# One table for x and states, attributes turned during the sort, and 1152 rows instead of one for nodes without an edge

**Trace summary.** One profiled execution on the slowest core, in us unless ns is written; L12 is line 12 of the kernel. 1 busy time (PEld: TensorE's weight loads), 2 busy tenths in 40 slices (PEclk: granted clock), 3 DMA queues, 4 the chain that ended last, 5 costly groups with the idle time before them and its releaser, 6 DMA issues. The chain is left out here.

```text
span 6110.9 us, 85515 instructions
## 1 busy us (share of the span) xinstructions
PE 4083.9 (67%) x15111; PEld 2121.7 (35%) x15111; DVE 4738.5 (78%) x9072; ACT 3268.7 (53%) x5658; POOL 4313.4 (71%) x4877
## 2 busy tenths in 40 slices
PE   0102566655599997999977777775999677777700
PEld 0000222222244443666643333332444344444400
DVE  6887999999699997667756666665999676666689
ACT  1112555555477776888877777775776333333200
POOL 6777777777666664656547777776887577777763
PEclk9999955555699998999988888887999878888855
DMA  3442333323466666999944444442333233333388
GB/s 111 134 154 78 87 87 87 87 83 86 103 171 173 172 172 138 188 185 197 194 120 123 126 125 122 126 121 77 95 95 95 58 70 70 70 69 69 81 328 333
DMA packets 949963, 773.07 MB, mean 127 GB/s; under 512 B 661199, under 2 KB 727708, under 8 KB 945875
## 3 DMA queue, kind: packets, MB, share of 16 engines
q1 hardware_dynamic: 817197, 613.52, 34.4%
q0 software_dynamic: 125504, 131.83, 12.9%
q10 hardware_dynamic: 7174, 26.80, 1.1%
HBM read 472.43 MB, written 310.28 MB: 128 GB/s over the span
## 5 line engine op out<-in xcount | busy, mean ns | idle before, releaser
L224 ACT ACT_TABLE_LOAD x511 | 655.6, 1283 | 79.2 <-PEq L337 27.4
L1008 POOL DMA_INDIRECT l_rows<-x,l_num x392 | 444.4, 1134 | 150.0 <-issue 92.9
L1044 POOL DMA_INDIRECT m<-l2s_out,l2s_snum x392 | 396.3, 1011 | 135.8 <-issue 88.6
L1008 POOL DMA_INDIRECT l_rows<-eo,l_num x392 | 387.8, 989 | 146.8 <-issue 96.0
L1008 POOL DMA_INDIRECT l3a_rows<-m,l3a_num x392 | 411.3, 1049 | 106.2 <-issue 89.9
L1044 POOL DMA_INDIRECT xg<-l3b_out,l3b_snum x392 | 395.1, 1008 | 113.0 <-issue 89.7
L1044 POOL DMA_INDIRECT x<-l_out,l_snum x392 | 392.4, 1001 | 107.0 <-issue 91.5
L1248 POOL DMA_INDIRECT pre_src_rows<-in_x,all_idx_src x376 | 379.4, 1009 | 123.2 <-issue 123.2
L1008 POOL DMA_INDIRECT l_rows<-in_x,l_num x392 | 387.5, 988 | 106.6 <-issue 92.6
L1008 POOL DMA_INDIRECT l3b_rows<-g_rows,l3b_num x392 | 387.2, 988 | 106.2 <-issue 91.2
L1008 POOL DMA_INDIRECT l2s_rows<-vc_rows,l2s_num x392 | 383.3, 978 | 106.2 <-issue 93.4
(11 more groups left out here) (419 smaller groups left out, 13636.9 us busy)
## 6 DMA issues: line engine op xcount, KB each, us to landing
l_far<-far_d SPq DMA_DIRECT2D x196, 256.0 KB, 3.5
xg<-l2s_bg_row SPq DMA_DIRECT2D x97, 512.0 KB
dl_xin<-xg SPq DMA_DIRECT2D x31, 1600.0 KB, 10.7
l2s_bg_x<-x SPq DMA_DIRECT2D x97, 260.0 KB, 2.9
x<-ts_row SPq DMA_DIRECT2D x31, 812.5 KB
l_keep<-keep_d SPq DMA_DIRECT2D x196, 128.0 KB, 7.0
xs<-l_xT SPq DMA_DIRECT2D x98, 256.0 KB
hs<-l_hT SPq DMA_DIRECT2D x98, 256.0 KB
```

Of the source, the lines that this page charges most:

```text
L224: act.add_instruction(mybir.InstLoadActFuncSet(name=nc.get_next_instruction_name(), ins=[], outs=[], act_func_set_id=which))
L1008: pool.indirect_dma_start(self.buf[k.q][:, j, at:at + w], None, table, bass.IndirectOffsetOnAxis(ap=self.num[k.q][:, m, j:j + 1], axis=0)) ...
L1044: pool.indirect_dma_start(self.table, bass.IndirectOffsetOnAxis(ap=self.num[k.q][:, j:j + 1], axis=0), self.out[k.q][:, j, 0:self.cols], N ...
```

**Starting point.**

- time, median of 3 runs: 6131.08 us (6127.27 to 6132.24)
- the profiled execution: 6112.65 us
- its span: 6110.9 us
- busy: VectorE, GpSimd, TensorE, ScalarE: 4738.5, 4313.4, 4083.9, 3268.7 us
- moved by DMA: 773.07 MB in 949,963 packets, 661,199 of them under 512 B

**Computes.**

```python
x = x + gat(h, edge_index)                  # softmax over the edges of a destination
x = x + gatv2(h, edge_index, edge_attr_16)  # 4 heads, batch norm over all nodes, gelu
#   g = leaky_relu(xl[src] + xr[dst] + edge_attr @ W_e); logits = einsum('ehc,hc->eh', g, att)
#   alpha = exp(logits - amax[dst]) / (sum + 1e-16); out = segment_sum(xl[src] * alpha, dst)
#   mean = out.mean(axis=0); var = out.var(axis=0); gelu((out - mean) * rsqrt(var + eps) * gamma + beta + x)
x = x + qkv_edges(h, edge_index, edge_attr_18)  # softmax over the edges of a source
#   qe = q[s]*scale + edge_attr @ q_rpe_w + q_rpe_b; ke = k[t] + ...; ve = v[t] + ...
#   compat = einsum('ehd,ehd->eh', qe, ke); attn = softmax by s; out = segment_sum(ve * attn, s)
x = x + gru(h, weights, src, dst, rel_type)     # two rounds, then a norm over all nodes
```

**Change tried.** Attributes of both kinds are loaded together during the sort, 512 edges at a time, turned on TensorE, copied by ScalarE after a level's payload, and stored in a table `eaT`, three blocks in four levels; the two stages load them turned. x and states of a chunk lie side by side in one table `xh`. Nodes without an edge point to 1041 of 1152 equal rows (`NONE`, 128 partitions of `NONE_ROWS` = 9) at the end of `eo1` and `g_rows`. In the second convolution the sums of the batch norm come from products of the rows with themselves (`Gram`), biases go in with the attributes' product through a row of ones, and three small operations move from VectorE to ScalarE or go. In the edge stage the transposed sums have two banks, one copy takes keys and values, and the attributes' four products come before the four others. 14 source gathers run earlier. The last stage's addition of the shift moves from GpSimd to VectorE.

```diff
+                    i = Attrs.at_level(n)
+                    if i is not None:
+                        attrs.copy_out(act, i)
...
+                    i = Attrs.at_level(m)
+                    if i is not None:
+                        attrs.turn(pe, c, i)
...
+    def climb_on(self, dve, k, score):
+        top, far = self.top[k.u], self.far[k.u]
+        dve.wait_ge(self.far_loaded[k.u], 16 * (k.t + 1))
+        return dve.tensor_tensor_scan(top[:, 1:CE + 1], far[:], score, FAR if k.start else self.top[1 - k.u][:, CE:CE + 1], ALU.add, ALU.max)
+    def carry_on(self, act, k):
+        return act.activation(self.top[k.u][:, 0:1], self.top[1 - k.u][:, CE:CE + 1], ACT.Copy)
+    def bottom_on(self, act, c):
+        _, den = self.halves()
+        return act.activation(self.rden[:], den[:, :, :, 0], ACT.Identity, bias=c.tiny[:, 0:1])
...
+class Gram(Stats):
+    def __init__(self, s):
+        super().__init__(s)
+        self.ones, self.sum, self.diag = s.sb("gram_ones", [D, P]), s.sb("gram_sum", [D, 1]), s.sb("gram_diag", [D, P])
+    def begin(self, pe, c):
+        pe.matmul(self.p[0:D, 0:D + 1], c.zero_rows[:, 0:D], c.ident[:, 0:D + 1], start=True, stop=False, skip_group_check=True)
+    def add(self, pe, rows, done):
+        for j in range(TPC):
+            ins = pe.matmul(self.p[0:D, 0:D + 1], rows[:, j, 0:D], rows[:, j, 0:D + 1], start=False, stop=False, skip_group_check=True)
+        ins.then_inc(done, 1)
+    def finish(self, pe, c):
+        pe.matmul(self.p[0:D, 0:D + 1], c.zero_rows[:, 0:D], c.ident[:, 0:D + 1], start=False, stop=True, skip_group_check=True
+                  ).then_inc(self.summed, 1)
+        pe.wait_ge(self.row_out, 1)
+        pe.matmul(self.p[:, 2 * P:3 * P], self.ones[:], self.diag[:], start=True, stop=True).then_inc(self.spread, 1)
+    def take_row(self, dve, step, c):
+        step(dve.memset(self.ones[:], 1.0))
+        step(dve.tensor_scalar(self.sum[:], self.p[0:D, D:D + 1], 1.0 / c.N, None, ALU.mult))
+        step(dve.tensor_scalar(self.diag[:, 0:D], c.ident[0:D, 0:D], self.sum[:, 0:1], None, ALU.mult))
+        step(dve.scalar_tensor_tensor(self.diag[:, D:P], self.p[0:D, 0:D], 1.0 / c.N, c.ident[0:D, 0:D], ALU.mult, ALU.mult))
 def edge_rows(table, k):
...
+        for i in range(3):
+            attrs.load(sp, c, i)
+        for n in range(2 * pieces + 8):
+            i = Attrs.at_level(n)
+            if i is not None:
+                attrs.load(sp, c, i + 3)
+                attrs.store(sp, i - 2)
+            elif n < 2 * pieces:
+                keep(n // 4)
+                fetch(n // 4 + 2)
+        attrs.done(sp)
...
-            pool.memset(s.row[u][:, :, 0:POS].bitcast(I32), c.NCH * CE).then_inc(s.no_pos, 1)
+            pool.iota(s.row[u][:, :, 0:POS].bitcast(I32), pattern=[[1, NR], [0, 1]], base=c.NCH * CE, channel_multiplier=NONE_ROWS - 1
+                      ).then_inc(s.no_pos, 1)
...
+        return None if n % 4 == 3 else n // 4 * 3 + n % 4
...
+    def load(self, sp, c, i):
+        if i >= self.total:
+            return
+        q, r = i % 4, i // 4
+        if i < 4:
+            sp.wait_ge(self.cleared, 8)
+        else:
+            sp.wait_ge(self.turned, i - 3)
+        tiles, rest = (TPC, 0) if i < self.total - 1 else ((c.E - i * CE) // P, (c.E - i * CE) % P)
+        for table, at, w in ((self.ea16, 1, 16), (self.ea18, AT18 + 1, 18)):
+            sp.dma_start(self.rows[q][:, 0:tiles, at:at + w],
+                         table[i * CE:i * CE + tiles * P, :].rearrange("(j p) f -> p j f", p=P)).then_inc(self.loaded[q], 16)
+            if rest:
+                sp.dma_start(self.rows[q][0:rest, tiles, at:at + w], table[i * CE + tiles * P:c.E, :]).then_inc(self.loaded[q], 16)
...
+    def store(self, sp, i):
+        if not 0 <= i < self.total:
+            return
+        q = i % 4
+        sp.wait_ge(self.copied, i + 1)
+        sp.dma_start(self.eaT[i * D:(i + 1) * D, :], self.T[q][:]).then_inc(self.T_saved[q], 16)
...
+    def turn(self, pe, c, i):
+        if i >= self.total:
+            return
+        q, u = i % 4, i % 2
+        if i >= 2:
+            pe.wait_ge(self.copied, i - 1)
+        pe.wait_ge(self.loaded[q], 32 * (i // 4 + 1) + (32 if i == self.total - 1 and c.E % P else 0))
+        for j in range(TPC):
+            ins = pe.transpose(self.p_T[u][:, j * P:(j + 1) * P], self.rows[q][:, j, :], c.ident[:])
+        ins.then_inc(self.turned, 1)
+    def copy_out(self, act, i):
+        if i >= self.total:
+            return
+        q, u = i % 4, i % 2
+        if i >= 4:
+            act.wait_ge(self.T_saved[q], 16 * (i // 4))
+        act.wait_ge(self.turned, i + 1)
+        act.activation(self.T[q][:], self.p_T[u][:], ACT.Copy).then_inc(self.copied, 1)
...
-        kept = Kept(s, 2 * D)
+        kept = Kept(s, D + 1)
         norm = NormT(s, "n")
...
-        xT = [s.sb(f"xT{q}", [P, CE]) for q in range(4)]
-        hT = [s.sb(f"hT{q}", [P, CE]) for q in range(4)]
-        ea = EdgeAttr(s, edge_attr, 16, 0, norm.p_var)
+        both = [s.sb(f"both{q}", [P, 2 * CE]) for q in range(4)]
+        xT, hT = ([b[:, a * CE:(a + 1) * CE] for b in both] for a in range(2))
+        ea = [s.sb(f"ea{q}", [32, CE]) for q in range(4)]
+        ea_loaded = [s.sem(f"ea_loaded{q}") for q in range(4)]
...
-                        sp.dma_start(feature_rows(xs, old), xT[old.q][:]).then_inc(x_saved[old.q], 16)
-                    if old_h:
-                        hold(sp, norm.done, old_h.n)
-                        sp.dma_start(feature_rows(hs, old_h), hT[old_h.q][:]).then_inc(h_saved[old_h.q], 16)
+                        hold(sp, norm.done, old.n)
+                        sp.dma_start(feature_rows(xh, old), both[old.q][:]).then_inc(both_saved[old.q], 16)
...
-                        ea.load(sp, c, k1)
-                sp.dma_start(eo1[c.NCH * CE:c.NCH * CE + 1, :], c.zero_rows[0:1, :]).then_inc(none_saved, 16)
+                        if not k1.round:
+                            hold(sp, m["g_summed"], k1.n - 4)
+                        sp.dma_start(ea[k1.q][:], eaT[bass.ds(k1.i * D, 32), :]).then_inc(ea_loaded[k1.q], 16)
...
+                    if k4 and not k4.start:
+                        act.wait_ge(m["climbed"], k4.n - 1)
+                        sm.carry_on(act, k4).then_inc(m["carried_on"], 1)
+                    if k6:
+                        if not k6.start:
+                            act.wait_ge(kept.out_ready, k6.n - 1)
+                        act.wait_ge(sm.sums_turned, k6.n)
+                        sm.bottom_on(act, c).then_inc(m["bottomed"], 1)
...
-                        act.activation(g[0:D, :], p_g[k3.u][0:D, :], ACT.Identity, bias=c.b_g1[0:D, 0:1])
-                        act.activation(g[D:P, :], p_g[k3.u][0:D, :], ACT.Relu, bias=c.b_g1[0:D, 0:1]).then_inc(m["g_ready"], 1)
+                        act.activation(g[0:D, :], p_g[k3.u][0:D, :], ACT.Copy)
+                        act.activation(g[D:P, :], p_g[k3.u][0:D, :], ACT.Relu).then_inc(m["g_ready"], 1)
...
-                    if k6:
-                        act.wait_ge(kept.out_ready, k6.n)
-                        act.activation(kept.out[k6.q][:, :, D:P], kept.out[k6.q][:, :, 0:D], ACT.Square).then_inc(m["sums_ready"], 1)
-                    if k2:
-                        ea.copy_out(act, k2.n)
...
-                        bottom = step(sm.bottom(dve, k6.n))
-                    if k4:
-                        brought = sm.carry(dve, step, k4)
                     if k5:
...
-                        step.ended(bottom)
+                        dve.wait_ge(m["bottomed"], k6.n)
                         inverse = step(sm.invert(dve))
                     if k4:
-                        step.ended(brought)
                         dve.wait_ge(m["scored"], k4.n)
-                        topped = step(sm.climb_to(dve, k4, p_score[:]))
+                        sm.climb_on(dve, k4, p_score[:]).then_inc(m["climbed"], 1)
...
-                        step.ended(topped)
+                        dve.wait_ge(m["climbed"], k4.n)
                         sm.shift_near(dve, k4, p_score[:])
+                        if not k4.start:
+                            dve.wait_ge(m["carried_on"], k4.n - 1)
                         carried = step(sm.carry_far(dve, k4))
...
-                        dve.tensor_copy(last[k6.u][:], c.last_d[:, bass.ds(k6.i * TPC, TPC)]).then_inc(m["last_ready"], 1)
...
-                        dve.scalar_tensor_tensor(w, p_g[k4.u][D:P, :], c.b_l1[D:P, 0:1], w, ALU.add, ALU.mult).then_inc(m["valued"], 1)
+                        dve.tensor_tensor(w, p_g[k4.u][D:P, :], w, ALU.mult).then_inc(m["valued"], 1)
...
-                        hold(pe, ea.ready, k3.n)
-                        pe.matmul(p_g[k3.u][:], c.w_e1[:].rearrange("p a f -> p (a f)"), ea.T[0][0:16, :], start=True, stop=False)
+                        hold(pe, ea_loaded[k3.q], 16 * (k3.r + 1))
```

(153 more changed lines are left out.)

122 lines of the change are left out of this document (54 added, 68 removed).

**Forecast.** Bounds: VectorE in the sort and second convolution, DMA engines and TensorE in the edge stage, VectorE slowed by GpSimd over nearly full transfers in the last. 6131 - 48 - 70 - 25 + 5, about 5990 us; range 5930 to 6055.

**Effect.** Faster: a run takes 3.5% less time than it did.

The changed kernel takes 5910.25 us (median of 4 runs, 5904.53 to 5918.42) against 6129.18 us (4 runs, 6123.48 to 6132.24): a ratio of 0.9645, 95% interval 0.9628 to 0.9662, faster by 219 us. The forecast was 5990 us, with a range that ended at 5930.

What follows compares the result with a forecast made beforehand.

Steps and rivals of the forecast that it cites:

- the one on the edge stage: Edge stage: relieving the full DMA engines and TensorE together cuts a chunk from about 7.0 to 6.3 us, about 70 us.
- may help: Edge stage: spreading the rows of edgeless nodes may help the gathers as well; no size of its own.
- The relief of TensorE: Edge stage: four attribute transposes leave TensorE, 0.62 us a chunk (60.5 us over 98); the transposed sums get a second bank.
- The short packets: Edge stage: 512 short attribute packets become 32 long ones, relieving the full DMA engines; part of the 70 us.
- The second convolution: forecast 48 us: Second convolution: small operations leave full VectorE, some 0.5 us off each of 98 chunks, about 48 us.
- The last stage: forecast 25 us: Last stage: without GpSimd's 4.43 us addition beside them, four VectorE operations fit under the transfers; some 25 us gained.
- The sort: charged 5 us: Sort: about 100,000 short attribute packets lift the DMA share from 0.44 to 0.85 or more; 5 us added.
- The way to a slower kernel: Sort: short packets fill the DMA engines, ScalarE waits for blocks, sort 200 us longer, about 6190 us; slower given 0.09.

**Why the prediction was wrong.**

The direction was right and the size was not: 141 us were forecast and 219 came. The step that failed is the one on the edge stage: its term, the largest of the sum, rested on the wrong cause and had half the size that was measured. The terms for the second convolution and the last stage had the right mechanism and the wrong size, one too large by 21.5 us and one too small by 13.4, so these two misses cancel in part.

- **The edge stage: forecast 70 us, measured 137.5, and by another cause.** The prediction read the full DMA engines (0.99 of their time taken by packets) as too many short packets and gave the gain to the attributes that leave the stage and to the transposes that leave TensorE; pointing the nodes without an edge to 1041 equal rows instead of one was only something that "may help". The main cause is that spread. In the kernel before, some 300 of the 512 rows gathered for a chunk (an estimate from the number of nodes without an edge) were one and the same row of 256 bytes, and a gathered packet of 1 KB took 287 ns against 70 ns after the change. With the whole change but one row again, the stage took 683.0 us, as long as the 680.1 us before it, and the kernel 6051.41 us. With the spread of the rows alone in the kernel before, the stage took 609.9 us and the kernel fell from 6117.96 to 6033.95 us. Why a row that is read over and over is slow stays open.
- **The relief of TensorE was real, but it stood behind that.** With the spread alone TensorE was busy for all of a stretch of 350 us, at 6.29 us a chunk. The rest of the change brought 5.59 us, where ScalarE is busy for 344 of 350. Three limits lay close together, at 7.0, 6.3 and 5.6 us a chunk; the prediction took the first two away at once and allowed for one step only. How the second step of 67 us divides between the removed transposes, the second bank of the transposed sums and the joined table of x and states was not tried.
- **The short packets were not a cause.** With the attributes' 512 rows of 72 bytes a chunk loaded again in the changed kernel's edge stage, it took 542.5 us instead of 542.6 and the kernel 5909.54 us, at a DMA share of 1.08. In the trace of the kernel before, the split by queue already showed it: the gathers' 5% of the packets took 32 of the 99 points of the share. The Trainium skill, "Perfetto Trace Analysis", section "Identifying the Most-Contended Engine", calls the occupancy of 16 DMA engines misleading. The traces agree: a share of 0.99 went with 192 GB/s and 0.95 with 248.
- **The second convolution: forecast 48 us, measured 26.5.** The mechanism held, small operations that leave a full VectorE (492 of 500 us before, 494 after) shorten its chunk, but the term was sized by adding the durations of three of them (0.175, 0.153 and 0.15 us). They overlap their neighbours: the copy of 0.15 us had the next scan start 0.08 us after it. And the scan of the maxima, which now takes its first value from the other buffer, lasts 1.28 us instead of 1.19. With the addition before the reciprocal and the column copy back on VectorE a chunk took 7.61 us instead of 7.52, so moving them is worth 0.10 us a chunk and not 0.33.
- **The last stage: forecast 25 us, measured 38.4, mechanism right.** The prediction took GpSimd's addition to slow VectorE's operations on 128x1600 elements. It does: of 96 such operations before, 30 took 5.05 to 5.18 us beside an addition and 65 took 1.82, and all take 1.82 us now that VectorE does the addition itself. With this one move made in the kernel before, the stage fell from 277.7 to 239.0 us and the kernel by 32.5. The term was too small because it took the transfers, at 0.9 of the DMA engines' time, for the floor: they moved 349 GB/s then and move 417 now, at a share of 1.00. VectorE's own time gives the size, 98 us that the 30 lose against 58 us for the addition. The Trainium skill, "SBUF — State Buffer", section "Who interferes with whom", states that a VectorE instruction with both inputs in SBUF contends with a GpSimd instruction that reads SBUF. The trace agrees, by 1.82 us alone against 5.05 and more beside one.
- **The sort: charged 5 us, cost nothing.** The attributes' packets raised the DMA share from 0.44 to 0.76 rather than 0.85, and the sort took 452.4 us against 452.7. The way to a slower kernel that was named there, ScalarE waiting for blocks of attributes, did not open.

**What to carry to other kernels.**

When a default entry of a table is read by a large share of a gather's rows, give it copies: 25 side by side were as good as 1041, and a single one cost 70 us in the kernel before, where TensorE was the next limit, and 140 in the changed one. Read a full DMA share by queue, and divide each queue's time by its packets, before deciding what to remove. Price a small operation on a full engine by the distance from its start to the next start in the timeline, not by its duration, and take even that as too much: two of 0.175 and 0.153 us took 0.28 us from start to start, and moving them gave 0.10. Where a mean lies between two kinds of one operation, count the slow ones: 30 of 3.27 us extra gave the last stage's size.

**What the hardware showed that was not expected.**

- One row read over and over slows its readers. In the edge stage a gathered packet took 287 ns from one row and 70 ns from many. In the last of the graph stages, whose chunks take about 10 us and whose DMA share is 0.33, gathers of the same kind and scatters together took 111 ns a packet with one row and 80 ns with the rows spread alone, and the stage took 1006.6 us with one row and 1002.8 with many, while other runs with many rows took up to 1006.9: there it set nothing. Why a gather is slowed less there was not tried.
- The times of packets can add up to more than the DMA engines' time: a share of 1.08 was shown, and the stage took 542.5 us with it and 542.6 at 0.95.
- TensorE's granted clock in the sort fell from 1.00 to 0.55, close to the lower of its two levels, 1.2 of 2.4 GHz, with 492 of its instructions in 400 us (busy for 118 us) where there had been 136 (33 us). Four other runs with the same work there showed 0.62 to 0.67. It cost nothing: VectorE sets the pace there and in the first convolution that follows, and these took 452.4 and 996.4 us (the latter from its first scan to its last) against 452.7 and 996.3.
